# A recommender tower on one core: who copies the last one-hot feature, where the dense input comes in, and when the last tile's gathers may start

## Chip, cores and metric

The kernel runs on one core of a Trainium2 chip. The metric is the device time of one execution in microseconds (us); the time before is the median of three runs.

## What is computed

512 samples, each with one dense vector and 26 embedding vectors of 128 numbers (row `ids[:, f]` of table `f`), give 27 vectors. All dot products of pairs of them go with the dense vector (twice) through a three-layer perceptron:

```python
e = jnp.stack([tbl_0[ids[:, 0]], ..., tbl_25[ids[:, 25]]], axis=1)
all_vecs = jnp.concatenate([dense_proj[:, None, :], e], axis=1)
interactions = jnp.einsum('bnd,bmd->bnm', all_vecs, all_vecs)
interact_flat = interactions[:, rows, cols]          # pairs n < m of 27
z = jnp.concatenate([dense_proj, interact_flat], axis=1)
h = jnp.concatenate([z, r_dense_proj], axis=1)       # 607 wide
h = jnp.maximum(h @ W_top1 + b_top1, 0.0)            # 512
h = jnp.maximum(h @ W_top2 + b_top2, 0.0)            # 256
y = h @ W_top3
```

## The kernel before

The samples form four tiles of 128. The tensor `vec` holds, for each tile and sample, the 27 vectors with the 128 numbers of each along the partitions. It is filled in two ways.

**One-hot features.** Twelve features with tables of 1000 or 1250 rows are looked up by matmul. They form eight rounds, `("hot", 0)` to `("hot", 7)`, of one or two features. Each table comes in whole (`load_tables` on SyncE's queue, `tab_raw`, three slots), beside its ids (`ids_bc`). Pieces of two rows per partition are split by ScalarE into a high part (`tab_hi`, L375) and by VectorE into a low part (`tab_lo`, L468); VectorE also compares ids with row numbers (`hot`, L465). TensorE multiplies both parts (L560, L566) into a bank of `fill_ps`, for all four tiles at once. `piece_used` and `fill_made` are the semaphores that TensorE raises.

**Gathered features.** The other 14 come by 56 indirect DMAs on GpSimd's queue (L352), one per tile and feature, in the batches `("batch", t, i)` of 4, 4, 3 and 3, into eight slots of `gathered`; a batch that reuses a slot waits for the transposes (L586) of the batch eight before it. `AFTER_HOT` holds three early ones until one-hot work has gone far enough. The dense input, `("dense",)`, is loaded by SyncE and transposed in the same way.

A bank of `fill_ps` is copied into `vec` by ScalarE or VectorE (L252 for a one-hot feature, L255 for dense, L259 for a batch); `BY_DVE` says by which.

**Gram.** `("gram", t, u)` is a unit of eight groups of four samples of tile `t`: small matmuls (L600, 64 rows of the trace per unit) into `gram_ps`, two banks. The first unit of all waits until every one-hot feature is copied. ScalarE (L420) and VectorE (L493) take the wanted half of each unit, VectorE transposes the tile (L500). Then `turn`, `l1`, `h1t` and `l2` are the turn to rows, the first layer, its transpose and the second layer of a tile.

`order_of_work` writes out by hand one list, `STEPS`; TensorE, ScalarE and VectorE all walk through it in this order, each doing its share and waiting on semaphores. GpSimd only issues gathers, in order of batches, and SyncE the loads.

Of the kernel before, what the change touches and what calls it, by code (L numbers as in the profile page):

```python
# [25 lines left out]
UNITS = GROUPS // UNIT  # L26
# [12 lines left out]
NH = len(ONEHOT)  # L39
# [11 lines left out]
TSLOTS = 3  # L51
# [3 lines left out]

AFTER_HOT = {(0, 1, 0): 7, (0, 1, 2): 11, (0, 2, 1): 15}

FBANKS = 4

WARM_UPS = 16  # L60
# [15 lines left out]
def order_of_work():  # L76

    def gram(t, *units):
        return [("gram", t, u) for u in units]

    def batch(t, i):
        return [("batch", t, i)]

    def hot(r):
        return [("hot", r)]

    out = hot(0) + hot(1) + hot(2) + [("dense",)] + batch(0, 0) + hot(3) + batch(0, 1) + hot(4)
    out += batch(0, 2) + batch(0, 3) + hot(5) + batch(1, 0) + hot(6) + batch(1, 1) + batch(1, 2)
    out += hot(7) + batch(1, 3) + batch(2, 0) + gram(0, 0, 1, 2, 3) + batch(2, 1) + gram(1, 0) + batch(2, 2)
    out += [("turn", 0)] + gram(1, 1) + [("l1", 0)] + gram(1, 2) + [("h1t", 0)] + batch(2, 3) + gram(1, 3)  # L90
    out += [("l2", 0)] + gram(2, 0) + [("turn", 1)] + batch(3, 0) + gram(2, 1) + [("l1", 1)] + gram(2, 2)
    out += [("h1t", 1)] + batch(3, 1) + gram(2, 3) + [("l2", 1)] + batch(3, 2) + [("turn", 2), ("l1", 2)]
    out += batch(3, 3) + [("h1t", 2)] + gram(3, 0, 1, 2, 3)
    out += [("l2", 2), ("turn", 3), ("l1", 3), ("h1t", 3), ("l2", 3)]
    return out

# [3 lines left out]
FILLS = []  # L100
# [5 lines left out]
FILL_OF = {s: i for i, s in enumerate(FILLS)}  # L106
# [1 line left out]
                               + [("batch", t, i) for t in range(TILES) for i in range(NB)])  # L108
LAST_FILL = [max(i for i, s in enumerate(FILLS) if s[0] != "batch" or s[1] == t) for t in range(TILES)]

BY_DVE = [i >= FILL_OF["fill", NH - 1] for i in range(len(FILLS))]
L2_BANK = FBANKS - 1
LAST_HOT = FILL_OF["fill", NH - 1]

FREED = [b for b in [(LAST_HOT + 1 + k) % FBANKS for k in range(FBANKS)] if b != L2_BANK]
BANK_OF = [i % FBANKS if i <= LAST_HOT else FREED[(i - LAST_HOT - 1) % len(FREED)] for i in range(len(FILLS))]
# [18 lines left out]
def build(nc, ins, out):  # L135
# [4 lines left out]
    with ExitStack() as ctx:  # L140
# [8 lines left out]
        dense = sb("dense", [P, TILES, D], F32)  # L149
# [11 lines left out]
        hot = sb("hot", [P, HOTS, WIDE, TILES * P], F32R)  # L161
# [58 lines left out]
        fill_made = sem("fill_made")  # L220
        dense_turned = sem("dense_turned")
        fill_copied_act = sem("fill_copied_act")
        fill_copied_dve = sem("fill_copied_dve")
        gram_made = sem("gram_made")
# [23 lines left out]
        def fill_copy(copy, step, bank):  # L248

            src = fill_ps[:, bank, :]  # L250
            if step[0] == "fill":
                return copy(vec[:, :, :, FIRST_HOT + step[1]].rearrange("p t (g s) -> p t g s", s=S),  # L252
                            src.rearrange("p (s g t) -> p t g s", t=TILES, s=S))
            if step[0] == "dense":
                return copy(vec[:, :, :, 0].rearrange("p t (g s) -> p t g s", s=S),  # L255
                            src.rearrange("p (t s g) -> p t g s", t=TILES, s=S))
            n = len(BATCHES[step[2]])
            first = FIRST_GATHERED + sum(len(b) for b in BATCHES[:step[2]])
            return copy(vec[:, step[1], :, first:first + n].rearrange("p (g s) n -> p g s n", s=S),  # L259
                        src[:, 0:n * P].rearrange("p (n s g) -> p g s n", n=n, s=S))  # L260
# [26 lines left out]
        @block.sync  # L287
        def _(sp):
            def load_tables(r):

                slot = r % TSLOTS
                if r >= TSLOTS:
                    sp.wait_ge(hot_made, PIECE * (piece(r - TSLOTS, 0) + NK[r - TSLOTS] // PIECE))
                n = len(ROUNDS[r])
                own_ids = ins["ids_hot"][FIRST_OF[r]:FIRST_OF[r] + n, :].rearrange("(o n) q -> o (n q)", o=1)
                sp.dma_start(ids_bc[:, slot, 0:n, :].rearrange("p n q -> p (n q)"),
                             own_ids.to_broadcast([P, n * TILES * P])).then_inc(bc_landed[slot], 16)
                if r >= TSLOTS:
                    sp.wait_ge(tab_lo_made, piece(r - TSLOTS, 0) + NK[r - TSLOTS] // PIECE)
                for k, f in enumerate(ROUNDS[r]):  # L300
                    src = tables[f].rearrange("(p k) d -> p (k d)", p=HP)
                    first = FIRST_PIECES * PIECE * D if r == 0 else 0
                    for a, b in ((0, 112), (112, HP)):
                        sp.dma_start(tab_raw[a:b, slot, k, first:NK[r] * D], src[a:b, first:]) \
                            .then_inc(table_landed[slot], 16)

            sp.dma_start(ids_sb[:], ins["ids"].rearrange("(q t) f -> q t f", t=TILES)).then_inc(ids_landed, 16)
            for r in range(NR):
                load_tables(r)
                if r == TSLOTS - 1:  # L310
                    sp.dma_start(dense[:], ins["r_dense_proj"].rearrange("(q t) d -> q t d", t=TILES)) \
                        .then_inc(dense_landed, 16)
                if r == NR - 2:
                    for k in range(THIRDS):
                        sp.dma_start(w1_raw[:, k, :], ins["w1_pairs"][k]).then_inc(w1_landed[k], 16)
            sp.dma_start(w1_dense[:], W1[0:D, :]).then_inc(dense_w1_landed, 16)
            sp.dma_start(w1_second[:], W1[D + NPAIRS:D + NPAIRS + D, :]).then_inc(dense_w1_landed, 16)
            sp.dma_start(second[:], ins["second"]).then_inc(second_landed, 16)
            sp.dma_start(w2_raw[:], W2.rearrange("(k p) n -> p k n", p=P)).then_inc(w2_landed, 16)
            sp.dma_start(b2_raw[:], ins["b_top2"].rearrange("(a n) -> a n", a=1).to_broadcast([2, HID2])) \  # L320
                .then_inc(b2_landed, 16)
            sp.dma_start(w3_bc[:], ins["W_top3"].rearrange("n o -> o n").to_broadcast([P, HID2])) \
                .then_inc(w3_landed, 16)
            sp.wait_ge(y_made, TILES)
            sp.dma_start(out.rearrange("(q t) o -> q (t o)", t=TILES), y[:]).then_inc(out_written, 16)
            sp.wait_ge(out_written, 16)

        @block.gpsimd
        def _(pool):
            nc.gpsimd.iota(row_id8_i[:], pattern=[[1, 8]], base=0, channel_multiplier=8).then_inc(row_ids_made, 1)  # L330
            nc.gpsimd.iota(row_id10_i[:], pattern=[[1, 10]], base=0, channel_multiplier=10) \
                .then_inc(row_ids_made, 1)
            nc.gpsimd.memset(ident[:], 0.0).then_inc(ident_zeroed, 1)
            pool.wait_ge(ident_zeroed, 1)
            nc.gpsimd.affine_select(out=ident[:], in_=ident[:], compare_op=ALU.not_equal, fill=1.0, base=0,  # L335
                                    pattern=[[-1, P]], channel_multiplier=1).then_inc(ident_made, 1)
            pool.wait_ge(ident_made, 1)
            nc.gpsimd.memset(turned_hi[96:P, :, :, :].bitcast(F32), 1.0).then_inc(bias_rows_set, 1)
            pool.wait_ge(bias_rows_set, 1)
            nc.gpsimd.memset(turned_lo[96:P, :, :, :].bitcast(F32), 0.0).then_inc(bias_rows_set, 1)  # L340
            nc.gpsimd.memset(ones[:].bitcast(F32), 1.0).then_inc(ones_set, 1)
            pool.wait_ge(bias_rows_set, 2)
            pool.wait_ge(ids_landed, 16)
            for t in range(TILES):
                for i in range(NB):
                    n = t * NB + i
                    if n >= GSLOTS:
                        pool.wait_ge(fill_made, FILL_OF["batch", (n - GSLOTS) // NB, (n - GSLOTS) % NB] + 1)
                    for j, f in enumerate(BATCHES[i]):
                        if (t, i, j) in AFTER_HOT:  # L350
                            pool.wait_ge(hot_made, AFTER_HOT[t, i, j])
                        pool.indirect_dma_start(  # L352
                            out=gathered[:, n % GSLOTS, j, :], out_offset=None, in_=tables[f],
                            in_offset=bass.IndirectOffsetOnAxis(ap=ids_sb[:, t, f:f + 1], axis=0),
                        ).then_inc(batch_landed[n % GSLOTS], 16)
# [94 lines left out]
        def _(dve):  # L450
# [6 lines left out]
            for c, (r, i) in enumerate(PIECES):  # L457
# [5 lines left out]
                for k in range(PIECE):  # L463
                    j = PIECE * i + k
# [10 lines left out]
            for k in range(THIRDS):  # L475
                dve.wait_ge(w1_hi_made, k + 1)
                nc.vector.tensor_tensor(w1_lo[:, k, :], w1_raw[:, k, :], w1_hi[:, k, :].bitcast(F32),
                                        ALU.subtract).then_inc(w1_lo_made, 1)

            dve.wait_ge(fill_made, LAST_HOT + 1)  # L480
            fill_copy(nc.vector.tensor_copy, FILLS[LAST_HOT], BANK_OF[LAST_HOT]).then_inc(fill_copied_dve, 1)
            dve.wait_ge(second_landed, 16)
            for step in STEPS:
                kind = step[0]
# [228 lines left out]
```

## Time and profile before

| | us |
|---|---|
| median of 3 runs (lowest to highest) | 142.5 (141.78 to 143.07) |
| profiled execution, its own time | 141.44 |
| its span in the trace | 139.6 |
| TensorE matmul busy | 105.2 (75% of the span) |
| VectorE busy | 80.8 |
| GpSimd busy (56 gathers) | 63.1 |
| ScalarE busy | 46.5 |

1.84 us of the profiled execution lie outside its span. The mean granted TensorE clock is 0.864 of full speed.

### The profile page before, as it was taken

The page shows a single profiled execution, that of the slowest core. Times are in us where ns is not written, and L with a number is a line of the kernel's source. Part 1 is how long each engine was busy: PE and PEld are TensorE (multiplying, and loading weights), DVE is VectorE, ACT ScalarE, POOL GpSimd, SP SyncE. Part 2 cuts the span into 40 slices and gives each one's busy share as a digit, 9 for nine tenths or more (in the row PEclk, how much of TensorE's full clock was granted, in tenths as well). Part 3 has the DMA queues.
Part 4 walks back from the last instruction along what each step waited for, and adds up shares of the span by engine and source line. Part 5 has one row for each costly group of instructions (what it writes and reads, how often), then busy time and mean ns, then how long its engine had stood idle before and what let it go on. Part 6 is the DMA issues. An engine that isn't in the chain of part 4 may idle for free.

```text
span 139.6 us, 3349 instructions
## 1 busy us (share of the span) xinstructions
PE 105.2 (75%) x1428; PEld 80.0 (57%) x1428; DVE 80.8 (58%) x159; ACT 46.5 (33%) x88; POOL 63.1 (45%) x67
## 2 busy tenths in 40 slices
PE   5999999998029200299999994337899999985963
PEld 5655577785017100177888863227668869765742
DVE  5999999993050000897999689002675716442511
ACT  2345568462010000842772850002614213141130
POOL 7678887787778771476082289770000000000000
PEclk9999999999755555558999999655999999999999
DMA  3999999999968991022011020120000000000000
GB/s 67 285 253 288 257 273 266 255 261 243 253 213 125 277 305 42 6 51 56 0 38 40 5 52 21 45 56 19 5 5 5 5 5 5 0 5 5 0 0 1
DMA packets 7087, 14.28 MB, mean 102 GB/s; under 512 B 1993, under 2 KB 3397, under 8 KB 7073
## 3 DMA queue, kind: packets, MB, share of 16 engines
q1 hardware_dynamic: 4972, 10.14, 28.8%
q0 software_dynamic: 1792, 3.67, 10.0%
q10 hardware_dynamic: 308, 0.26, 0.6%
q8 instruction: 11, 0.18, 0.5%
q14 instruction: 4, 0.02, 0.1%
HBM read 14.06 MB, written 0.00 MB: 101 GB/s over the span
## 4 chain that ended last, share of the span: by engine, by line
PE 42%; issue 14%; another core or an unknown queue 13%; ACT 13%; DMA 8%; DVE 6%; SPq 1%; ACTq 1%; DVEq 0%
PE gram_ps L600 9%; DMA tab_raw<-in_tbl 8%; PE fill_ps L560 7%; PE fill_ps L566 6%; ACT vec L252 4%; ACT tab_hi L375 4%; PE l_ps L623 3%; DVE hot L465 2%; PE fill_ps L586 2%; PE l_ps L630 2%; PE l_ps L626 2%; PE l_ps L627 2%; PE fill_ps L653 2%; PE turn_ps L638 2%
## 5 line engine op out<-in xcount | busy, mean ns | idle before, releaser
L352 POOL DMA_INDIRECT gathered<-in_tbl,ids_sb x56 | 60.6, 1082 | 29.7 <-issue 16.3
L465 DVE TENSOR_SCALAR hot<-ids_bc,row_id 125x512 fp32r<-125x512 int16 (+1 forms) x68 | 39.2, 618 | 23.7 <-remote 14.2
L560 PE MATMUL fill_ps<-hot,tab_hi 125*128 125x512 f32 x102 | 36.2, 438 | 19.4 <-ACT vec L252 12.3
L560 PEld LDWEIGHTS fill_ps<-hot,tab_hi 125*128 125x128 f32 x102 | 20.2, 204 | 27.8 <-ACT vec L252 12.7
L566 PE MATMUL fill_ps<-hot,tab_lo 125*128 125x512 f32 x102 | 35.6, 432 | 0.0
L375 ACT CAST tab_hi<-tab_raw 125x256 fp32r<-125x256 f32 (+1 forms) x34 | 17.2, 526 | 39.3 <-remote 15.6
L566 PEld LDWEIGHTS fill_ps<-hot,tab_lo 125*128 125x128 f32 x102 | 19.0, 201 | 6.6 <-issue 1.1
L600 PE MATMUL gram_ps<-vec 128*32 128x27 f32 x1024 | 14.8, 203 | 9.1 <-issue 6.8
L600 PEld LDWEIGHTS gram_ps<-vec 128*32 128x32 f32 x1024 | 12.5, 118 | 12.4 <-issue 11.7
L468 DVE TENSOR_TENSOR tab_lo<-tab_raw,tab_hi 125x256 fp32r<-125x256 f32 (+1 forms) x34 | 18.7, 549 | 1.2 <-issue 0.6
L493 DVE COPY_PREDICATED pairs<-second,gram_ps 128x104 f32<-128x104 int32 x16 | 4.3, 270 | 18.4 <-ACT pairs L420 18.4
L252 ACT COPY vec<-fill_ps 128x512 f32<-128x512 f32 x11 | 11.6, 1128 | 2.8 <-PE fill_ps L566 1.5
L420 ACT COPY pairs<-gram_ps 128x112 f32<-128x112 f32 x16 | 4.0, 252 | 22.5 <-remote 13.0
L586 PE MATMUL fill_ps<-ident,gathered 128*128 128x128 f32 x56 | 9.2, 294 | 0.0
L586 PEld LDWEIGHTS fill_ps<-ident,gathered 128*128 128x128 f32 x56 | 7.4, 153 | 1.1 <-issue 0.2
L259 DVE COPY vec<-fill_ps 128x384 f32<-128x384 f32 (+1 forms) x9 | 5.5, 617 | 2.2 <-PE fill_ps L586 2.2
L528 DVE TENSOR_TENSOR hot<-turn_ps,h1t_hi 128x512 fp32r<-128x512 f32 x4 | 2.8, 692 | 6.3 <-ACT h1t_hi L447 6.3
L441 ACT ACTIVATE h<-l_ps 128x512 f32<-128x512 f32 x4 | 2.4, 597 | 10.8 <-PE l_ps L630 10.8
L626 PE MATMUL l_ps<-w_hi,turned_hi 128*128 128x512 f32 x12 | 5.8, 484 | 0.0
L259 ACT COPY vec<-fill_ps 128x512 f32<-128x512 f32 (+1 forms) x7 | 4.3, 654 | 2.9 <-remote 2.9
L543 PE MATMUL turn_ps<-ident 128*128 128x128 f32 x16 | 3.7, 424 | 1.7 <-POOL ident L335 1.7
L627 PE MATMUL l_ps<-w_lo,turned_hi 128*128 128x512 f32 x12 | 4.7, 395 | 0.0
(54 smaller groups left out, 80.0 us busy)
## 6 DMA issues: line engine op xcount, KB each, us to landing
tab_raw<-in_tbl SPq DMA_DIRECT2D x8, 448.0 KB
tab_raw<-in_tbl SPq DMA_DIRECT2D x3, 560.0 KB
ids_bc<-in_ids_hot SPq DMA_DIRECT2D x4, 256.0 KB
gathered<-in_tbl,ids_sb POOLq DMA_INDIRECT x56
w_raw<-in_w_pairs SPq DMA_DIRECT2D x3, 256.0 KB
ids_bc<-in_ids_hot SPq DMA_DIRECT2D x4, 128.0 KB
w_raw<-in_W_top SPq DMA_DIRECT2D x1, 512.0 KB
tab_raw<-in_tbl SPq DMA_DIRECT2D x8, 52.0 KB
```

What stands on the lines that cost most here:

```text
L252: return copy(vec[:, :, :, FIRST_HOT + step[1]].rearrange("p t (g s) -> p t g s", s=S), src.rearrange("p (s g t) -> p t g s", t=TILES, s=S))
L259: return copy(vec[:, step[1], :, first:first + n].rearrange("p (g s) n -> p g s n", s=S), src[:, 0:n * P].rearrange("p (n s g) -> p g s n" ...
L352: pool.indirect_dma_start(out=gathered[:, n % GSLOTS, j, :], out_offset=None, in_=tables[f], in_offset=bass.IndirectOffsetOnAxis(ap=ids_sb ...
L375: nc.scalar.copy(tab_hi[0:HP, c % PSLOTS, 0:n, :], tab_raw[0:HP, r % TSLOTS, 0:n, PIECE * D * i:PIECE * D * (i + 1)]) \
L465: nc.vector.tensor_scalar(hot[0:HP, (PIECE * c + k) % HOTS, 0:n, :], ids_bc[0:HP, slot, 0:n, :], row_id[0:HP, j:j + 1], None, ALU.is_equal ...
L468: nc.vector.tensor_tensor(tab_lo[0:HP, c % PSLOTS, 0:n, :], tab_raw[0:HP, slot, 0:n, PIECE * D * i:PIECE * D * (i + 1)], tab_hi[0:HP, c % ...
L560: nc.tensor.matmul(into, tab_hi[0:HP, c % PSLOTS, f, k * D:(k + 1) * D], hot[0:HP, (PIECE * c + k) % HOTS, f, :], start=(i == 0 and k == 0 ...
L566: used = nc.tensor.matmul(into, tab_lo[0:HP, c % PSLOTS, f, k * D:(k + 1) * D], hot[0:HP, (PIECE * c + k) % HOTS, f, :], start=False, stop ...
L586: last = nc.tensor.transpose(into[:, j * P:(j + 1) * P], v, ident[:])
L600: last = nc.tensor.matmul(gram_ps[QUAD * s:QUAD * (s + 1), i % GBANKS, g * VECS:(g + 1) * VECS], own, own[:, 0:VECS], start=True, stop=True)
L626: nc.tensor.matmul(l1_ps[:], turned_hi[:, t % 2, k, :], w1_hi[:, k, :], start=False, stop=False)
L627: nc.tensor.matmul(l1_ps[:], turned_hi[:, t % 2, k, :], w1_lo[:, k, :], start=False, stop=False)
```

## The change

Four edits.

- `BY_DVE` begins at `("batch", 2, 0)` in place of the last one-hot feature. So ScalarE copies the last one-hot feature and `("batch", 1, 3)`; the separate copy on VectorE ahead of its walk is gone.
- The dense load stands behind the tables of the fourth round on SyncE's queue, and the dense step behind `hot(3)`.
- The first gather of the last tile waits until TensorE has finished all four gram units of tile 0 (`AFTER_GRAM`); the 13 gathers behind it follow in the queue.
- In `STEPS`, `batch(2, 1)` stands between the second and third gram unit of tile 0, `batch(2, 2)` ahead of `gram(1, 0)`, and `gram(3, 0)` ahead of `h1t` of tile 2.

```diff
+AFTER_GRAM = {(3, 0, 0): UNITS}
...
-    out = hot(0) + hot(1) + hot(2) + [("dense",)] + batch(0, 0) + hot(3) + batch(0, 1) + hot(4)
+    out = hot(0) + hot(1) + hot(2) + batch(0, 0) + hot(3) + [("dense",)] + batch(0, 1) + hot(4)
...
-    out += hot(7) + batch(1, 3) + batch(2, 0) + gram(0, 0, 1, 2, 3) + batch(2, 1) + gram(1, 0) + batch(2, 2)
...
+    out += hot(7) + batch(1, 3) + batch(2, 0) + gram(0, 0, 1) + batch(2, 1) + gram(0, 2, 3) + batch(2, 2)
...
-    out += batch(3, 3) + [("h1t", 2)] + gram(3, 0, 1, 2, 3)
...
+    out += [("turn", 2), ("l1", 2)] + batch(3, 3) + gram(3, 0) + [("h1t", 2)] + gram(3, 1, 2, 3)
...
-BY_DVE = [i >= FILL_OF["fill", NH - 1] for i in range(len(FILLS))]
+BY_DVE = [i >= FILL_OF["batch", 2, 0] for i in range(len(FILLS))]
...
-                if r == TSLOTS - 1:
+                if r == TSLOTS:
                     sp.dma_start(dense[:], ins["r_dense_proj"].rearrange("(q t) d -> q t d", t=TILES)) \
...
+                        if (t, i, j) in AFTER_GRAM:
+                            pool.wait_ge(gram_made, AFTER_GRAM[t, i, j])
...
-            dve.wait_ge(fill_made, LAST_HOT + 1)
-            fill_copy(nc.vector.tensor_copy, FILLS[LAST_HOT], BANK_OF[LAST_HOT]).then_inc(fill_copied_dve, 1)
```

TensorE's queue from the last one-hot matmuls to the first layer of tile 0, before and then after. Here a gram unit counts 32, and `gathered` x7 is batches (1, 3) and (2, 0).

```order
L566 MATMUL fill_ps<-hot,tab_lo 128x512 x2
L586 MATMUL fill_ps<-ident,gathered 128x128 x7
L600 MATMUL gram_ps<-vec 32x27 x128
L586 MATMUL fill_ps<-ident,gathered 128x128 x4
L600 MATMUL gram_ps<-vec 32x27 x32
L586 MATMUL fill_ps<-ident,gathered 128x128 x3
L610 MATMUL turn_ps<-ident,by_sample 126x128 x3
```

```order
L567 MATMUL fill_ps<-hot,tab_lo 128x512 x2
L587 MATMUL fill_ps<-ident,gathered 128x128 x7
L601 MATMUL gram_ps<-vec 32x27 x64
L587 MATMUL fill_ps<-ident,gathered 128x128 x4
L601 MATMUL gram_ps<-vec 32x27 x64
L587 MATMUL fill_ps<-ident,gathered 128x128 x3
L601 MATMUL gram_ps<-vec 32x27 x32
```

The four units of tile 0 are now cut in two by batch (2, 1), and batch (2, 2) stands ahead of the first unit of tile 1.

ScalarE's queue from its last pieces to the first units of tile 0, before and then after (`w_hi` is the last split of the first layer's weights, `pairs` the take of a gram unit):

```order
L375 CAST tab_hi<-tab_raw 125x256 x2
L382 CAST w_hi<-w_raw 128x512
L420 COPY pairs<-gram_ps 128x14x8 x4
L424 CAST hot<-w_raw 128x1024
L426 CAST b_hi<-b_raw 2x256
```

```order
L379 CAST tab_hi<-tab_raw 125x256 x2
L386 CAST w_hi<-w_raw 128x512
L254 COPY vec<-fill_ps 128x512
L261 COPY vec<-fill_ps 128x128x3
L424 COPY pairs<-gram_ps 128x14x8 x4
```

The copies of the last one-hot feature and of batch (1, 3) are ScalarE's now, ahead of the first gram unit.

## Rows read from the trace of the kernel before

**Rows 1.** The page: busy time, share of the span, instructions.
```profile
PE 105.2 (75%) x1428; PEld 80.0 (57%) x1428; DVE 80.8 (58%) x159; ACT 46.5 (33%) x88; POOL 63.1 (45%) x67
```

**Rows 2.** The chain that ended last, around the first gram: start, us, what.
```profile
85.50 0.93 DVE vec L252
...
86.57 0.85 PE gram_ps L600 x43
87.42 0.49 issue
...
94.11 1.10 issue
95.21 2.68 PE gram_ps L600 x165
97.89 0.79 PE fill_ps L586 x4
```

**Rows 3.** Busy time by stretch, instructions in brackets; then clock, DMA share, GB/s.
```profile
69.00:76.00 7.00, 7.00 (x34) 5.81 (x32) 7.00 (x13) 4.07 (x8) 4.24 (x4) 1.00 0.15 39
79.00:86.50 7.50, 5.64 (x28) 4.11 (x27) 6.42 (x14) 3.34 (x8) 6.38 (x4) 1.00 0.12 28
...
87.40:95.20 7.80, 2.40 (x33) 1.60 (x32) 0.03 (x1) 0.00 (x0) 4.90 (x6) 0.54 0.20 53
95.20:97.90 2.70, 2.69 (x176) 2.62 (x176) 0.83 (x3) 0.76 (x3) 0.00 (x0) 0.50 0.03 6
```

**Rows 4.** GpSimd in order of time, the 14 gathers of the last tile.
```profile
69.50 1.17 POOL L352 DMA_INDIRECT gathered<-in_tbl,ids_sb  x1 [4.20 <-PE fill_ps L586]
...
73.64 1.01 POOL L352 DMA_INDIRECT gathered<-in_tbl,ids_sb  x1 [0.30 <-issue]
...
83.19 3.14 POOL L352 DMA_INDIRECT gathered<-in_tbl,ids_sb  x1 [0.30 <-issue]
86.63 0.94 POOL L352 DMA_INDIRECT gathered<-in_tbl,ids_sb  x1 [0.31 <-issue]
...
92.88 0.94 POOL L352 DMA_INDIRECT gathered<-in_tbl,ids_sb  x1 [0.30 <-issue]
```

**Rows 5.** ScalarE in order of time, 81 to 96 us.
```profile
81.67 0.67 ACT L382 CAST w_hi<-w_raw 128x512 fp32r<-128x512 f32 x1
95.35 0.25 ACT L420 COPY pairs<-gram_ps 128x112 f32<-128x112 f32 x1 [13.01 <-remote]
```

**Rows 6.** Groups by line: the copy of a one-hot feature on either engine.
```profile
L252 ACT COPY vec<-fill_ps 128x512 f32<-128x512 f32 x11 | 11.6, 1128 | 2.8 <-PE fill_ps L566 1.5 <-issue 1.1
...
L252 DVE COPY vec<-fill_ps 128x512 f32<-128x512 f32 x1 | 1.0, 1000 | 0.0
```

**Rows 7.** TensorE in order of time: last one-hot matmuls, later and last gram units.
```profile
83.16 0.72 PE L566 MATMUL fill_ps<-hot,tab_lo 125*128 125x512 f32 x2
...
100.71 0.76 PE L600 MATMUL gram_ps<-vec 128*32 128x27 f32 x64
...
122.39 0.49 PE L586 MATMUL fill_ps<-ident,gathered 128*128 128x128 f32 x3
...
123.82 1.31 PE L600 MATMUL gram_ps<-vec 128*32 128x27 f32 x128
125.47 0.94 PE L600 MATMUL gram_ps<-vec 128*32 128x27 f32 x87 [0.34 <-DVE pairs L493]
127.81 0.56 PE L600 MATMUL gram_ps<-vec 128*32 128x27 f32 x41 [1.40 <-issue]
```

**Rows 8.** ScalarE and TensorE in order of time, early stretch.
```profile
18.40 1.14 ACT L375 CAST tab_hi<-tab_raw 125x512 fp32r<-125x512 f32 x2 [1.58 <-DMA tab_raw<-in_tbl]
...
19.49 0.60 PE L586 MATMUL fill_ps<-ident,dense 128*128 128x128 f32 x4
...
21.58 1.18 ACT L255 COPY vec<-fill_ps 128x512 f32<-128x512 f32 x1
...
40.68 15.54 another core or an unknown queue
```

More of the change, by code:

```diff
@@ L85, in hot @@
         return [("hot", r)]
-    out = hot(0) + hot(1) + hot(2) + [("dense",)] + batch(0, 0) + hot(3) + batch(0, 1) + hot(4)
+    out = hot(0) + hot(1) + hot(2) + batch(0, 0) + hot(3) + [("dense",)] + batch(0, 1) + hot(4)
     out += batch(0, 2) + batch(0, 3) + hot(5) + batch(1, 0) + hot(6) + batch(1, 1) + batch(1, 2)
-    out += hot(7) + batch(1, 3) + batch(2, 0) + gram(0, 0, 1, 2, 3) + batch(2, 1) + gram(1, 0) + batch(2, 2)
-    out += [("turn", 0)] + gram(1, 1) + [("l1", 0)] + gram(1, 2) + [("h1t", 0)] + batch(2, 3) + gram(1, 3)
-    out += [("l2", 0)] + gram(2, 0) + [("turn", 1)] + batch(3, 0) + gram(2, 1) + [("l1", 1)] + gram(2, 2)
-    out += [("h1t", 1)] + batch(3, 1) + gram(2, 3) + [("l2", 1)] + batch(3, 2) + [("turn", 2), ("l1", 2)]
-    out += batch(3, 3) + [("h1t", 2)] + gram(3, 0, 1, 2, 3)
+    out += hot(7) + batch(1, 3) + batch(2, 0) + gram(0, 0, 1) + batch(2, 1) + gram(0, 2, 3) + batch(2, 2)
+    out += gram(1, 0) + [("turn", 0)] + gram(1, 1) + [("l1", 0)] + gram(1, 2) + [("h1t", 0)] + batch(2, 3)
+    out += gram(1, 3) + [("l2", 0)] + gram(2, 0) + [("turn", 1)] + batch(3, 0) + gram(2, 1) + [("l1", 1)]
+    out += gram(2, 2) + [("h1t", 1)] + batch(3, 1) + gram(2, 3) + [("l2", 1)] + batch(3, 2)
+    out += [("turn", 2), ("l1", 2)] + batch(3, 3) + gram(3, 0) + [("h1t", 2)] + gram(3, 1, 2, 3)
     out += [("l2", 2), ("turn", 3), ("l1", 3), ("h1t", 3), ("l2", 3)]
```

## The prediction

> **What bounds the kernel now.** I began with the busy times [rows 1]: TensorE has matmuls for 105.2 of 139.6 us, VectorE for 80.8, and no engine is full, so the time hangs on waits and I went to the chain of waits. Around the first gram it shows the longest loss behind the start-up [rows 2]: the first unit waits for VectorE's copy of the last one-hot feature (0.93 on the chain), starts at 86.57, runs for 0.85, and then comes "issue", time in which TensorE waits for nothing that is recorded, again and again until 95.21. Only then do the last 165 gram rows run in 2.68. The stretches say it more sharply [rows 3]: from 87.4 to 95.2 TensorE begins 33 gram matmuls, 4.2 per us; from 95.2 to 97.9 it begins 176, 65 per us, at the same half clock (0.54 and 0.50). So the clock isn't the cause. I call 87.4 to 95.2 the crawl. It costs the whole core, since ScalarE sits idle for 13.01 before its take of the first unit [rows 5].
>
> What runs beside the crawl are gathers [rows 4]: six are issued from 86.63 to 92.88, 1.25 apart, the last one ends at 93.82, and TensorE is free 1.39 later. The crawl begins 0.8 behind the first of the six. DMA is busy for only 0.20 of the stretch. Before that, gathers ran beside TensorE without harm, but there it needed little: 34 matmuls in 7 us from 69 to 76, 28 in 7.5 us from 79 to 86.5 [rows 3]. That is 4 to 5 per us, about the pace of the crawl. I take the rows to mean this: while gathers of this kind are in flight, TensorE gets through some 4 matmuls per us; one-hot work doesn't feel it, gram work does.
>
> **The change part by part.**
>
> *The last one-hot copy.* The last one-hot matmuls end at 83.16 + 0.72 = 83.88 [rows 7]. VectorE comes to the copy only behind its split of the first layer's weights. ScalarE is idle from 81.67 + 0.67 = 82.34 [rows 5], and its copy takes 1.13 against 1.00 [rows 6]. So the copy ends at about 85.1 and gram starts at about 85.2 in place of 86.57: **1.4 us gained**. Batch (1, 3), moved too, stands behind it and is first needed by tile 1. At worst this is worth 0, if something else holds the first unit.
>
> *The dense input.* 256 KB move behind the fourth round's tables, so ScalarE's wait of 1.58 for them at 18.40 gets shorter; ScalarE's copies of dense (1.18 for the larger, at 21.58) move behind the fourth round, and on SyncE's queue one issue comes behind that round's. What hides all of it is the stop that follows, in which the chain rests for 15.54 from 40.68 on something that isn't recorded [rows 8]. Neither copy is that stop. I take 0, and for the range 1 us to either side, as much as the wait that gets shorter. If that cover were gone, the edit would gain at most those 1.58.
>
> *The gate.* The first gather of the last tile was issued at 69.50, and the 14 ended with the one at 92.88 [rows 4]. Now all of them wait for four gram units. Behind the gate stand only these gathers; who waits for them are the batches of tile 3, the last of which TensorE transposes at 122.39 [rows 7]. For the first gram I then take the last one, which has no gathers beside it: 256 rows from 123.82 to 127.81 + 0.56 = 128.37, so 4.55, with a pause of 1.40 of its own [rows 7]. With the four transposes of batch (2, 1) inside (4 x 0.49 / 3 = 0.65), the first gram ends at 85.2 + 4.55 + 0.65 = 90.4, against 97.89 before [rows 2].
>
> Then the gate opens, and 14 gathers go out back to back. Six of them held TensorE until 95.21 - 86.63 = 8.58, which is 6 x 1.25 + 1.1. Fourteen hold it for 14 x 1.25 + 1.1 = 18.6, to **109.0**. Now gram units of tile 1 are what stands there. TensorE runs freely for the first 0.8 us (about batch (2, 2) and most of a unit of 64) and then for 17.8 us at 33 / 7.8 = 4.2 per us, which is 75 more. That is 3 + 64 + 3 + the greater part of the next unit: at 109.0 the kernel stands where it stood at 101.5, the end of the second unit of tile 1 (100.71 + 0.76) [rows 7]. **109.0 - 101.5 = 7.5 us lost**, with the 1.4 of the copy and the faster first gram already in it. That the gathers are late otherwise costs nothing: the last lands about 14 us ahead of its transposes, which move back too.
>
> The runtime page of the Trainium skill (Runtime: NRT & Kernel Launch, "Instruction fetch mechanics") says that instructions come in blocks of 16 KiB and that crossing into a new one is mostly hidden. The pause of 1.40 in the last gram disagrees with "mostly hidden" at gram pace; a crawl of many short stops doesn't look like it.
>
> *The order.* Batch (2, 1) between the units and batch (2, 2) ahead of tile 1 move seven transposes, under 0.2 us each, by a few us within TensorE's own queue: 0. Gram (3, 0) ahead of `h1t` of tile 2 could fill a short wait, but it needs VectorE's copy of the batch transposed at 122.39, and the 1.40 pause behind takes up what it gains: 0, from 0.6 gained to 0.4 lost.
>
> Sum: 141.44 + 7.5 = 148.9 for the profiled execution (139.6 of span and 1.84 around it). The median of the runs is 1.06 above that execution, so I forecast **150.0**. The bounds: if the gathers are 1.38 apart, as from 69.50 to 73.64 beside a busy VectorE [rows 4], 1.8 us more; if TensorE's raised semaphores come late as well (ScalarE's take of the first unit came only at 95.35), little on top; if the slow pace is somewhat better beside other work, 2 less. With the dense edit's 1, that is 147 to 152.
>
> **The rivals.**
>
> *The crawl goes and doesn't come back* (the other side). The gathers may hurt only while the other engines are idle: in the crawl VectorE is busy for 0.03 and ScalarE for 0.00 [rows 3], and in the stretches without harm both were at work. If tile 1's work keeps them busy, the gain is 1.4 + (97.89 - 86.57 - 4.55) = 8.2, less about 1 for a pause like the 1.40 that now comes sooner: 142.5 - 7.2 = **135.3**, 134 to 138. For it speaks that a gather took 3.14 at 83.19 beside VectorE, so the two do get in each other's way. Against it: crawling starves the other engines, so they are idle because TensorE is. It decides at the pace: over the 18.6 us TensorE must keep clearly more than half of its work.
>
> *The gathers are not the cause.* Then the crawl stays at the first gram, wherever the gathers are, and only the 1.4 of the copy remains: **141.1**. The gathers start at about 96.5 and end before 116, still ahead of 122.39. For it: 0.20 of DMA is little, and no semaphore links the matmuls of a unit to a gather. Against it: both ends of the crawl lie at the ends of the run of gathers.
>
> The SBUF page of the Trainium skill (SBUF — State Buffer, "SBUF: two separate sides") says that an engine's access and a DMA's cannot slow each other, and that TensorE never waits on anyone there. By that rule this rival holds. It speaks of SBUF ports alone; whether something else links the two no row shows.
>
> *In between.* Gathers slow the gram units but not the layers' wide matmuls, VectorE's work spreads them, and what the first gram gains is lost at tile 1: **142.5**, 140 to 145.
>
> **How the numbers follow.** Forecast 0.48; crawl gone 0.27; not the cause 0.13; in between 0.12. One per cent, 1.4 us, is about what a measurement of this kernel can tell from no change. Faster by more: 0.27, half of the second, a quarter of the third: 0.36. Slower by more: 0.48 and 0.03, so 0.51. Within: 0.13. Both signs hold much, so the range must reach to the gone crawl: 134.3 to 152; the forecast's own range is 147 to 152.
>
> **What the profile after would show.** Right: gram starts at about 85.2 behind ScalarE's copy; 256 rows of it in under 5.5 us with one or two pauses; the first gather of the last tile at about 90.4, then 14 in 17.5 us, beside them idle "issue" time of TensorE among gram rows of tile 1 at 4 to 5 per us, and full pace from about 109. Wrong: gram units of 0.76 beside those gathers (crawl gone), or few rows per us before the first of them (not the cause). The stop from 40.68 should end where it did, within 1 us; if it moves by several us, the dense edit was mispriced and the sum is off by that.

## The result, and the profile after

The changed kernel takes **153.65 us** (median of 10 runs, 152.43 to 155.34), the kernel before 142.79 (10 runs, 141.78 to 143.64). The ratio is 1.076, with a 95% interval of 1.071 to 1.081: slower by 10.9 us, where I had forecast 150.0, 7.5 slower. The direction and the place are as forecast; the time lies 1.65 us above the range. Here and below, medians are of all runs, while the ratios and their intervals leave out each run that lies more than 1.5% above the fastest of its kernel. The profiled execution took 153.27 us, its span 151.5. In the changed kernel's code the lines stand 1 to 4 further down: gram units are L601 (L600), transposes L587, gathers L356, the layer's matmuls L624 to L631.

The page, as in [rows 1]: TensorE is busy for 3 us more and the span is 12 us longer.

```profile
PE 108.3 (71%) x1428; PEld 80.7 (53%) x1428; DVE 79.7 (53%) x157; ACT 48.0 (32%) x90; POOL 60.0 (40%) x67
```

The chain that ended last, from the first gram on, which answers to [rows 2]:

```profile
83.83 1.08 ACT vec L254
85.04 1.30 PE gram_ps L601 x81
86.35 0.59 PE fill_ps L587 x4
86.94 0.72 PE gram_ps L601 x52
87.65 1.44 issue
89.09 0.71 PE gram_ps L601 x48
...
90.81 0.34 issue
91.15 0.32 PE gram_ps L601 x5
...
101.59 1.82 issue
103.41 0.33 PE gram_ps L601 x3
...
109.29 1.21 issue
110.49 0.74 PE gram_ps L601 x34
111.23 2.01 PE l_ps L624 x2
```

The first gram starts at 85.04 behind ScalarE's copy and is done at 89.80 with one pause of 1.44: the crawl of before is gone from here. At 90.81 it begins again, among the units of tile 1, and it ends only at 110.49.

GpSimd in order of time, as in [rows 4]: the first and the last of the 14 gathers behind the gate; they are 1.25 apart. The profile puts the first one's wait down to the transposes at L587, since they end last (90.28); what the code waits for is the last gram unit of tile 0, done at 89.80.

```profile
90.58 0.94 POOL L356 DMA_INDIRECT gathered<-in_tbl,ids_sb  x1 [25.78 <-PE fill_ps L587]
...
106.81 0.94 POOL L356 DMA_INDIRECT gathered<-in_tbl,ids_sb  x1 [0.30 <-issue]
```

The stretches, with the columns of [rows 3]:

```profile
90.90:97.00 6.10, 2.98 (x30) 1.74 (x31) 0.89 (x2) 0.44 (x2) 4.58 (x6) 0.52 0.19 47
97.00:104.00 7.00, 1.45 (x15) 1.03 (x16) 0.00 (x0) 0.00 (x0) 5.48 (x6) 0.50 0.23 56
104.00:110.40 6.40, 0.87 (x5) 0.45 (x5) 0.27 (x1) 0.25 (x1) 2.84 (x4) 0.50 0.15 41
110.40:116.20 5.80, 5.71 (x50) 3.72 (x50) 2.48 (x5) 0.73 (x2) 0.00 (x0) 0.60 0.00 0
116.20:124.00 7.80, 7.80 (x288) 6.45 (x288) 4.65 (x11) 2.67 (x7) 0.00 (x0) 1.00 0.02 4
```

Two things are to be read here. In the crawl TensorE begins 30 matmuls in 6.1 us, then 15 in 7, then 5 in 6.4: 4.9, 2.1 and 0.8 per us. The pace isn't constant, it falls. And behind the crawl the clock stays at half (1.2 GHz) for a while: from 110.40 to 116.20 the mean is 0.60. What stands there is the first layer of tile 0, whose matmuls are long. The same matmul takes 0.63 at half clock and 0.40 behind it:

```profile
113.46 0.63 PE L628 MATMUL l_ps<-w_lo,turned_hi 128*128 128x512 f32 x1
...
115.14 0.40 PE L628 MATMUL l_ps<-w_lo,turned_hi 128*128 128x512 f32 x1
```

ScalarE in order of time, which answers to [rows 5] and [rows 8]: the end of the early stop, the copy of the last one-hot feature, and its take of the first unit of tile 1.

```profile
56.61 1.14 ACT L379 CAST tab_hi<-tab_raw 125x512 fp32r<-125x512 f32 x2 [7.18 <-remote]
...
83.83 1.07 ACT L254 COPY vec<-fill_ps 128x512 f32<-128x512 f32 x1 [1.58 <-PE fill_ps L567]
...
108.39 0.25 ACT L424 COPY pairs<-gram_ps 128x112 f32<-128x112 f32 x1 [17.05 <-remote]
```

The first unit of tile 1 has all its 64 rows in the record by 93.68, and the turn behind it begins at 93.61; ScalarE takes it only at 108.39, 14.7 us later and 0.64 behind the end of the last gather. Before, the first unit of all had its 64 rows by 89.73 and was taken at 95.35, 5.6 later. So while gathers are out, TensorE is slow to begin matmuls, and what waits for their results goes on late too. The profile models the ends of matmuls, so it can't tell whether they finish late or only the signal comes late.

### The profile page after: what moved, and what is told of

Read it like the earlier page. It is cut to its first block, busy times and chain, and to the rows that moved or that the text cites. A ratio compares the mean times of both kernels' runs of the same rounds, so it can differ in the third digit from the quotient of the medians.

```text
span 151.5 us, 3349 instructions
## 1 busy us (share of the span) xinstructions
PE 108.3 (71%) x1428; PEld 80.7 (53%) x1428; DVE 79.7 (53%) x157; ACT 48.0 (32%) x90; POOL 60.0 (40%) x67
## 4 chain that ended last, share of the span: by engine, by line
PE 51%; issue 19%; DVE 10%; another core or an unknown queue 8%; ACT 6%; DMA 3%; ACTq 1%; DVEq 0%
PE fill_ps L567 11%; PE fill_ps L561 10%; PE gram_ps L601 9%; DVE hot L469 6%; PE fill_ps L587 3%; PE l_ps L624 3%; DMA tab_raw<-in_tbl 3%; DVE tab_lo L472 3%; PE l_ps L627 2%; PE l_ps L628 2%; ACT vec L254 2%; PE l_ps L631 2%; PE fill_ps L654 2%; PE turn_ps L639 2%
## 5 line engine op out<-in xcount | busy, mean ns | idle before, releaser
L356 POOL DMA_INDIRECT gathered<-in_tbl,ids_sb x56 | 57.5, 1026 | 46.8 <-PE fill_ps L587 25.8
L601 PE MATMUL gram_ps<-vec 128*32 128x27 f32 x1024 | 16.2, 198 | 18.6 <-issue 17.8
L601 PEld LDWEIGHTS gram_ps<-vec 128*32 128x32 f32 x1024 | 12.8, 112 | 23.4 <-issue 22.8
L254 ACT COPY vec<-fill_ps 128x512 f32<-128x512 f32 x12 | 12.8, 1118 | 4.3 <-PE fill_ps L567 3.1
L587 PE MATMUL fill_ps<-ident,gathered 128*128 128x128 f32 x56 | 8.4, 275 | 0.0
L587 PEld LDWEIGHTS fill_ps<-ident,gathered 128*128 128x128 f32 x56 | 6.7, 142 | 1.0 <-issue 0.2
L627 PE MATMUL l_ps<-w_hi,turned_hi 128*128 128x512 f32 x12 | 6.8, 570 | 0.0
L261 DVE COPY vec<-fill_ps 128x512 f32<-128x512 f32 (+1 forms) x8 | 5.1, 631 | 2.2 <-PE fill_ps L587 2.2
L624 PE MATMUL l_ps<-w_dense,dense_t 128*128 128x512 f32 x8 | 5.2, 743 | 0.0
L628 PE MATMUL l_ps<-w_lo,turned_hi 128*128 128x512 f32 x12 | 5.2, 435 | 0.0
```

The costliest lines, as they stand in the source:

```text
L356: pool.indirect_dma_start(out=gathered[:, n % GSLOTS, j, :], out_offset=None, in_=tables[f], in_offset=bass.IndirectOffsetOnAxis(ap=ids_sb ...
L587: last = nc.tensor.transpose(into[:, j * P:(j + 1) * P], v, ident[:])
L601: last = nc.tensor.matmul(gram_ps[QUAD * s:QUAD * (s + 1), i % GBANKS, g * VECS:(g + 1) * VECS], own, own[:, 0:VECS], start=True, stop=True)
L624: nc.tensor.matmul(l1_ps[:], dense_t[:, t, :], w1_dense[:], start=True, stop=False)
L627: nc.tensor.matmul(l1_ps[:], turned_hi[:, t % 2, k, :], w1_hi[:, k, :], start=False, stop=False)
```

## The experiments

Three sets of runs, each on one chip, with the kernel before beside it. Its medians there were 140.14 (e1 to e4; 138.36 to 143.37), 142.98 (e5 to e9; 140.34 to 143.48) and 140.40 (e10 to e13; 138.20 to 142.83). The second set has no ratios; there I compare lowest with lowest too.

### Which edit costs, and what in it

**e1_no_gate**, the change without its gate:

```diff
-AFTER_GRAM = {(3, 0, 0): UNITS}
+AFTER_GRAM = {}
```

> The changed kernel without the gate on the last tile's gathers, all else as changed. Gathers are the cause of the crawl: it comes back to the first gram (some 8 us at about 4 gram matmuls per us, ending with the last gather near 94 us), and none at tile 1; 142.8 less the 1.4 of the earlier copy, so 141 to 142.5. Order, dense or the copy are the cause of the loss: it stays near 153.

141.92 us (140.94 to 143.83), ratio 1.016 (0.995 to 1.038): the loss is gone, and whether the rest of the change gains or loses isn't decided. TensorE in order of time has the crawl back at the first gram, while gathers go out until 92.63, and none at tile 1:

```profile
83.94 0.85 PE L601 MATMUL gram_ps<-vec 128*32 128x27 f32 x77 [0.48 <-ACT vec L254]
85.18 0.34 PE L601 MATMUL gram_ps<-vec 128*32 128x27 f32 x14 [0.39 <-issue]
...
93.92 1.96 PE L601 MATMUL gram_ps<-vec 128*32 128x27 f32 x127 [0.23 <-issue]
```

**e2_gate_only**, the kernel before with the gate alone:

```diff
+AFTER_GRAM = {(3, 0, 0): UNITS}
...
+                        if (t, i, j) in AFTER_GRAM:
+                            pool.wait_ge(gram_made, AFTER_GRAM[t, i, j])
```

> The kernel before with the gate alone. Gate is the cause: the first gram runs at full pace, TensorE crawls beside 14 gathers at tile 1, and the time is 153 to 155. The other edits are the cause: near 143.

153.32 us (152.88 to 154.16), ratio 1.100 (1.085 to 1.114). The gate alone makes the whole loss. TensorE is free at 110.30, where the changed kernel has 110.49:

```profile
110.30 0.68 PE L604 MATMUL gram_ps<-vec 128*32 128x27 f32 x33 [0.53 <-issue]
```

**e3_no_last_gathers**, the change without the 14 gathers of the last tile (no loads in their place).

```diff
...
-            for t in range(TILES):
+            for t in range(TILES - 1):
```

> The changed kernel, in which the 14 gathers of the last tile are left out (tile 3 uses the rows that lie in the slots, so that part of the computation is missing). Gathers are the cause: no crawl anywhere, first gram ends near 90 and the rest follows without a stop: 134 to 136. Something in TensorE's own code at these places is the cause: a crawl is left at tile 0 or 1, 141 or more.

136.26 us (133.93 to 137.39), ratio 0.980 (0.963 to 0.996); what is left out is the lookup of tile 3's gathered features. No crawl anywhere; a unit of tile 1 takes what a free unit takes:

```profile
89.89 0.76 PE L601 MATMUL gram_ps<-vec 128*32 128x27 f32 x64
```

So the gathers are the cause, and in the changed kernel they cost some 17 us (153.65 - 136.26, on different chips). The next two put the same number of bytes back in another form.

**e4_plain_loads**, 14 plain loads of the same size on SyncE's queue behind the same gate, in place of the gathers:

```diff
+            sp.wait_ge(gram_made, UNITS)
...
+                    sp.dma_start(gathered[:, n % GSLOTS, j, :], tables[f][P * t:P * (t + 1), :]) \
...
```

> The changed kernel, in which the last tile's 14 gathers are 14 plain loads of the same size (128 rows of 512 bytes each) on SyncE's queue behind the same gate (other rows than the ids ask for, so tile 3's lookup is left out). The moved bytes are the cause: TensorE crawls beside them as before, some 150. The indirect DMA that GpSimd issues is the cause: no crawl, 134 to 137.

134.47 us (133.75 to 134.87), ratio 0.962 (0.951 to 0.974): no crawl. The loads go out from 88.68 to 97.45, and beside them a unit of tile 1 runs freely:

```profile
89.05 0.76 PE L613 MATMUL gram_ps<-vec 128*32 128x27 f32 x64
```

**e6_gpsimd_plain**, the same plain loads, issued by GpSimd from its own queue:

```diff
+                        if t == TILES - 1:
+                            pool.dma_start(gathered[:, n % GSLOTS, j, :], tables[f][P * t:P * (t + 1), :]) \
...
```

> The changed kernel, in which the last tile's 14 gathers are plain loads of the same size that GpSimd issues behind the same gate (other rows than the ids ask for, so tile 3's lookup is left out). What hurts is that GpSimd makes the transfer's descriptors: TensorE crawls as in the changed kernel, 150 or more. What hurts is the indirect form alone: 134 to 137.

133.69 us (131.54 to 136.02), against 142.98 of the kernel before on that chip (lowest with lowest 8.8 less). GpSimd and TensorE in order of time, then a stretch:

```profile
89.97 7.48 POOL L357 DMA_DIRECT2D gathered<-in_tbl  x14 [24.95 <-PE fill_ps L591]
```

```profile
89.77 0.76 PE L605 MATMUL gram_ps<-vec 128*32 128x27 f32 x64
...
92.40 0.76 PE L605 MATMUL gram_ps<-vec 128*32 128x27 f32 x64
```

```profile
89.90:97.40 7.50, 6.32 (x210) 4.53 (x207) 4.21 (x10) 2.72 (x7) 7.43 (x14) 1.00 0.37 108
```

DMA is busier here (0.37, 108 GB/s) than in any stretch of the crawl (0.23 and 56 at most), and so is GpSimd, but TensorE runs 210 matmuls at full clock. The page of this run also counts the same packets and bytes on the software queue as that of the changed kernel (with the 14 gathers left out, in e3, it is 1344):

```profile
q0 software_dynamic: 1792, 3.67, 10.4%
```

So neither the bytes, nor the queue and its packets, nor a busy GpSimd makes the crawl; what is left is what a gather has and these loads have not. That is more than one thing: its rows come from scattered places, named by ids, and each gather stands 1.25 from the next where the loads are 0.53 apart. No run separates these. I call them together the indirect form.

**e5_vector_busy**, the change with 24 chained adds of 128x512 on VectorE ahead of its first unit of tile 1, for the rival by which gathers hurt only beside idle engines:

```diff
+                    if i == UNITS:
+                        for k in range(24):
...
+                            nc.vector.tensor_tensor(w1_second[:], w1_dense[:], w1_dense[:], ALU.add) \
...
```

> The changed kernel with 24 further adds of 128x512 on VectorE (0.7 us each, some 16 us, their result unused), put ahead of its part of the first gram unit of tile 1, so that it is busy beside the held gathers. Gathers hurt only beside idle engines: the two gram units of tile 1 (128 matmul rows) run within 3 us of the gate's opening. Gathers hurt whatever VectorE does: some 4 rows per us or fewer from about 91 us on. The time itself says nothing, since the adds hold up VectorE's own part.

149.76 us, one run. The stretches of the crawl:

```profile
91.00:97.00 6.00, 3.48 (x44) 2.13 (x41) 5.76 (x10) 0.57 (x2) 4.78 (x5) 0.52 0.13 37
97.00:103.00 6.00, 2.67 (x41) 1.75 (x41) 5.73 (x9) 0.73 (x2) 4.78 (x5) 0.50 0.19 53
```

With VectorE busy for 11.5 of 12 us the crawl is there all the same: as far as VectorE goes, that rival falls (ScalarE had little work here either). But the pace holds at 41 to 44 in 6 us, where the changed kernel falls from 30 to 5, and the kernel with 24 useless adds is faster than the changed one by its single run (149.76; the changed kernel's lowest is 152.43). Gathers stand 1.45 apart here. VectorE's work spreads the gathers and seems to keep the pace up. One run on another chip is not enough to call the size shown.

This run also shows wide matmuls beside gathers, which go out until 110.66. The layer begins at 103.69, and its first eight matmuls follow each other without a pause until 108.32, each as long as at half clock without gathers; only then comes one pause of 1.68.

```profile
107.69 0.63 PE L633 MATMUL l_ps<-w_lo,turned_hi 128*128 128x512 f32 x1
```

### How the price depends on place and number

**e10_short_gate**, the change with the gate in front of the ninth gather of the last tile:

```diff
-AFTER_GRAM = {(3, 0, 0): UNITS}
+AFTER_GRAM = {(3, 2, 0): UNITS}
```

> The changed kernel with the wait moved from the first to the ninth gather of the last tile, so that 6 gathers stand behind it in place of 14. If each gather in flight costs TensorE's gram work its 1.25 us wherever it lies, the 6 run from about 90.6 to 97.8, gram work stands until about 99, and the time is that of the kernel before less 1 to 2 us: the crawl is moved, not made longer (140.5 to 142 beside 142.8). If a gather costs more beside tile 1 than beside the first gram, it is slower than before: at the 1.0 us per gather that the 14 cost more than the six did, 145 or more.

141.03 us (139.87 to 142.97), ratio 1.012 (1.005 to 1.019): neither of the two, slower than before by 1.7 us. TensorE in order of time shows a part of it:

```profile
97.51 0.93 PE L601 MATMUL gram_ps<-vec 128*32 128x27 f32 x50 [1.09 <-issue]
98.37 2.08 PE L624 MATMUL l_ps<-w_dense,dense_t 128*128 128x512 f32 x2
...
103.68 0.76 PE L601 MATMUL gram_ps<-vec 128*32 128x27 f32 x64
```

The crawl of six gathers is moved, not longer: from the first gather at 88.99 to its end at 97.51 it is 8.5 us, before 8.6. The first layer starts at 98.37. But the layer now stands right behind the crawl, while the clock is still at 0.50, and takes 103.68 - 98.37 = 5.3 us. In e11 below, without a gate, a free stretch of gram rows stands in between, the layer starts later, at 99.92, and needs 103.03 - 99.92 = 3.1. Against e11 it is 1.55 ahead when the layer starts, and 0.65 behind when the layer ends, of the 1.3 by which the two spans differ in the end (139.2 and 137.9).

**e11_copy_alone**, the kernel before with the edit of `BY_DVE` and the copy alone:

```diff
-BY_DVE = [i >= FILL_OF["fill", NH - 1] for i in range(len(FILLS))]
+BY_DVE = [i >= FILL_OF["batch", 2, 0] for i in range(len(FILLS))]
...
```

> The kernel before with one part of the change: ScalarE copies the last one-hot feature and batch (1, 3). Forecast's term: gram starts 1.4 us sooner. But if the gathers set when the crawl ends (at the last gather's landing, about 95.2), a sooner start of the gram gains nothing but the few rows that come before it: 0 to 0.5 us. With the term whole: 1.4 us faster.

139.47 us (138.59 to 141.15), ratio 0.986 (0.975 to 0.997): faster, by 1.4% or 2.0 us, with an interval from 0.4 to 3.5 us. That doesn't decide between the whole term (1.4) and a part of it. The trace does better. Ahead of the crawl 76 rows now run freely, where it was 50, and the crawl then ends with the gathers as before:

```profile
84.58 0.85 PE L598 MATMUL gram_ps<-vec 128*32 128x27 f32 x76 [0.48 <-ACT vec L252]
...
94.53 1.94 PE L598 MATMUL gram_ps<-vec 128*32 128x27 f32 x125 [0.50 <-issue]
```

The one-hot rounds end at 83.33 in this profile and at 83.88 before, so I count from there: the gram starts 1.25 later (before 2.69), which is the 1.4 of the term, and ends 13.1 later (before 14.0). At the end of the first gram 0.9 of the 1.4 is left. The end of the gathers swallows a part of it, not all.

### Looking for a faster kernel

Gathers run from early on and reach into the first gram, and the long stop from 40 to 56 us [rows 8] also lies in a run of back-to-back gathers. Both could be spared by placing gathers elsewhere.

**e8_tile2_held**, the kernel before with one more hold, in front of the third tile's gathers:

```diff
-AFTER_HOT = {(0, 1, 0): 7, (0, 1, 2): 11, (0, 2, 1): 15}
+AFTER_HOT = {(0, 1, 0): 7, (0, 1, 2): 11, (0, 2, 1): 15, (2, 0, 0): 42}
```

> The kernel before with tile 2's gathers (the 29th on) held until the 21st one-hot piece is made on VectorE. Gathers in flight also cause the long stop from 41 to 56 us, in which raised semaphores of TensorE come late: the stop ends some 8 us earlier, near 46 to 50, and the time falls to 133 to 138. The stop has another cause (table loads, the order of rounds): it ends near 56 and the time stays within 2 us of before, or rises by a microsecond or two.

138.99 us (138.74 to 142.28) against 142.98; lowest with lowest 1.6 less. ScalarE's wait in the stop is shorter by ten: it goes on at 45.48, where before it was 56.30.

```profile
45.48 1.66 ACT L375 CAST tab_hi<-tab_raw 125x512 fp32r<-125x512 f32 x3 [4.98 <-remote]
```

But this isn't the same point of the one-hot work: from there to the gram it takes 85.57 - 45.48 = 40.1 us, before 86.57 - 56.30 = 30.3. The gram starts 1.0 sooner, not 10.8, and the crawl is there as before. The forecast that the time falls with the stop (133 to 138) missed.

**e9_ten_slots**, the kernel before with ten slots of `gathered` (the second part of the dense weights shares the place of `h1`) and a hold at (2, 2, 0), so that the last gathers end before the gram:

```diff
-GSLOTS = 8
+GSLOTS = 10
...
```

> The kernel before with ten slots for gathered batches in place of eight (the second dense weight lies in the space of h1) and the 37th gather on held until the 21st one-hot piece is made, so that no more gathers than before stand ahead of 56 us. All 56 should then be issued by about 84 us, ahead of the first gram unit. Gathers are the cause of the crawl: it is gone, 134 to 137. Something else: near 142.

142.12 us (142.04 to 144.26) against 142.98, but lowest with lowest 1.7 more: no gain. The last gather ends at 89.17, and then the gram has no crawl, one pause of 1.60:

```profile
92.86 2.60 PE L600 MATMUL gram_ps<-vec 128*32 128x27 f32 x201 [1.92 <-DVE vec L252]
97.07 0.96 PE L600 MATMUL gram_ps<-vec 128*32 128x27 f32 x55 [1.60 <-issue]
```

But it starts at 92.86, 6.3 later than before. The gathers go on at 55.60 here (before at 57.42), and the stop has two parts (14.33 and 5.68 of ScalarE's waits, until 59.69).

**e12_held_and_copy** is e8 with the copy of e11.

> The kernel before with the copy on ScalarE and the hold of the third tile's first gather until VectorE's 42nd comparison, as in the run of the hold alone (4 us faster than before). If the end of the gathers sets the end of the crawl, the copy adds nothing to it: 139. If the start of the gram counts, 137.5.

139.14 us (137.81 to 140.68), ratio 0.984 (0.974 to 0.995). That is e11 again (139.47): the hold adds nothing that can be seen on this chip. The 4 us that I had taken from e8's medians aren't borne out.

**e13_held_copy_slots** is e12 with ten slots and the hold at 38 in place of 42.

> As the run before this one, but with ten slots for gathered batches (the second part of the dense weights shares h1's place) and the hold until comparison 38 in place of 42. If gathers beside gram rows are the whole cost and a hold around 40 is enough to shorten the early stop, the last gather lands before or just as the gram starts and the crawl is gone: 134 to 136. If the earlier release brings the early stop back, or the gathers still reach into the gram: 139 or more.

142.35 us (142.09 to 143.77), ratio 1.013 (1.002 to 1.024): slower. The gram has no crawl, but two stops of ScalarE stand early on, and the gram starts at 93.54.

```profile
48.98 0.62 ACT L375 CAST tab_hi<-tab_raw 125x512 fp32r<-125x512 f32 x1 [12.09 <-issue]
64.33 0.62 ACT L375 CAST tab_hi<-tab_raw 125x512 fp32r<-125x512 f32 x1 [14.73 <-remote]
```

So e9 and e13 have the same outcome: time saved at the gram is lost in the one-hot rounds. One-hot work, which I took to be immune, seems not to be so in a long run of gathers: where the run of back-to-back gathers ends at 42.92 (e8), 52.88 (before), 53.19 (e9) and 61.23 (e13), ScalarE goes on at 45.48, 56.30, 53.39 and 64.33. That is a pattern; no run leaves these gathers out. The fastest kernel that computes the whole, by its ratio to the kernel before, is e11, level with e12: the change without its gate, its order and its dense edit.

## Why the prediction was right, and where it was wrong

**The cause and the direction: right.** I took gathers in flight for what holds TensorE. e3 shows it (no gathers, no crawl), e2 that the gate alone makes the loss. "The gathers are not the cause" falls with e3, "the crawl goes and doesn't come back" with the changed kernel itself and e5. "In between" falls by its time (140 to 145), though two of its conditions are seen in e5: VectorE's work spreads the gathers, and wide matmuls hardly feel them. In the changed kernel VectorE had hardly any work in the crawl, since it waits for TensorE.

A further rival, which I had set aside only by its look, is that the stops of the crawl are fetches of instructions. The page of the changed kernel speaks against it:

```profile
q8 instruction: 11, 0.18, 0.5%
q14 instruction: 3, 0.02, 0.1%
```

These are 14 packets in the whole execution (15 before), and the crawl from 90.81 on has 17 pauses.

The Trainium skill (SBUF — State Buffer, "SBUF: two separate sides") says that transfers can't slow an engine's access. As far as bytes go, the runs agree: 108 GB/s beside the gram in e6 and no slower matmul. The gathers slow TensorE all the same, so something other than bytes through these ports links them.

**The copy: right at the start of the gram.** 85.2 forecast, 85.04 measured. The start alone proves little: e2, in which VectorE still makes this copy, starts at 85.07, because its one-hot rounds end 1.5 sooner. Counted from the end of the last one-hot matmuls, it is 85.04 - 83.79 = 1.25 against 86.57 - 83.88 = 2.69 before (2.69 in e2 too): 1.4 gained.

```profile
83.07 0.72 PE L567 MATMUL fill_ps<-hot,tab_lo 125*128 125x512 f32 x2
```

In a kernel whose crawl stays at the first gram, the time gains 2.0 (0.4 to 3.5) and the end of the gram 0.9 (e11).

**The dense input: right, as far as one trace tells.** I took 0. The early stop ends at 56.61 (56.30 before). It wasn't tried alone.

**The first gram: right.** Forecast to end at 90.4; it ended at 89.80, with one pause of 1.44 where I had counted the 1.40 of the last gram. That such a pause is a fetch of instructions, as the prediction has it, no run shows.

**The gate: its mechanism was right, three sizes in it were off.** This is the step that failed: the 7.5 for the gate, in which the end and the pace of the crawl were mis-sized and the clock behind it had no term. I had 18.6 us of crawl until 109.0, with 75 rows done, and so the state of 101.5. The path of the second unit of tile 1 shows the sum: it ends at 110.49 + 0.74 = 111.23, and was at 101.47 before, so 9.8 lost there in place of 7.5, and the layer behind it loses 1.9 more.

- *Its end.* 110.49, not 109.0: 1.5. The last gather ends at 107.75, as forecast within 0.2, and TensorE is free 2.74 later, where I had taken the 1.39 of before.
- *Its pace.* I carried the mean of a short crawl, 33 in 7.8 us, over 17.8 us. It is 50 in 19.5, since the pace falls (4.9, 2.1, 0.8 per us). The rows left undone, 35, ran in 0.74. Before showed a sign of it, in that the pauses near the end of its crawl were 1.10 and those at the start 0.49 [rows 2]; I read the mean over them.
- *The clock behind it.* No term of mine. The first layer of tile 0 takes 116.24 - 111.23 = 5.0 in place of 104.62 - 101.47 = 3.15, so 1.9 more. In e10 and e2, where the layer also stands right behind the crawl, it takes 5.3 and 5.6. Before, the rows behind the crawl were short gram rows, which feel half the clock less: 125 in 1.94 us (e11) against 128 in 1.31 at full clock [rows 7] is 1.5 times as long for each, while a step of the layer goes from 0.23 to 0.43. And the clock was at full when the layer began.

7.5 + 1.5 + 0.7 + 1.9 = 11.6, and the profiled executions differ by 153.27 - 141.44 = 11.8. The range ended at 152 since I had allowed 1.8 for gathers further apart and "little" for all else; the three misses together are 4.1. The miss by the median, 3.65, flatters the sum: I had put the median 1.06 above the profiled execution, and it was 0.38 above, so by the profiled execution the miss is 153.27 - 148.9 = 4.4. The 0.7 between them is luck. For the late signals I had put "little on top". On ScalarE's side they have no price that the profile shows: it has split the turn of tile 0 at 110.53 + 0.48 = 111.01, before TensorE comes to the layer. Whether late signals are also what holds TensorE itself isn't shown.

**The order: right in size, by the trace.** I took 0, at worst 0.4 lost. From the last transposes to the last layer's first matmul the changed kernel needs 142.27 - 133.86 = 8.41, before 130.45 - 122.39 = 8.06: 0.35 lost. TensorE stands idle ahead of gram (3, 0). The profile names no releaser, but VectorE copies the batch from 134.39 to 134.95, and the unit starts 0.1 later:

```profile
135.05 0.74 PE L601 MATMUL gram_ps<-vec 128*32 128x27 f32 x64 [0.70 <-issue]
```

Behind the pause of the last gram the clock can fall, which costs more. In e1 this pause was 1.52:

```profile
126.15 0.56 PE L601 MATMUL gram_ps<-vec 128*32 128x27 f32 x40 [1.52 <-issue]
```

```profile
127.00:130.00 3.00, 3.00 (x16) 3.00 (x16) 1.46 (x3) 0.00 (x0) 0.00 (x0) 0.52 0.02 5
```

From the start of the work behind the last gram to the end of the last tile's first layer e1 takes 133.48 - 126.64 = 6.84 us, e11 131.83 - 126.56 = 5.27: 1.6 more, from one profile of each. But this can't be laid to the order. The clock stays at full in e10, which has the new order and a longer pause (1.56), and it falls in e12, which has the old order and a shorter one (1.36). First e10, then e12, behind the last gram:

```profile
128.00:131.00 3.00, 3.00 (x19) 2.34 (x20) 2.01 (x5) 0.72 (x2) 0.00 (x0) 1.00 0.02 5
```

```profile
126.30:129.00 2.70, 2.70 (x13) 2.70 (x14) 1.22 (x2) 0.00 (x0) 0.00 (x0) 0.50 0.03 6
```

Why e1, which holds e11's copy, isn't faster than before is open; the new order was never tried alone.

**What stays open.** By what path an indirect gather holds up TensorE's queue and its signals is not shown; that plain loads of the same size, queue and packets do not is. Whether the scattered rows or the reading of ids does it was not tried. Why the pace falls in a long crawl, and whether VectorE's work is what keeps it up in e5, stays open too.

## What to carry to other kernels

A wait that moves disturbing work from one stage to another pays only if the second stage feels it less; price the disturber by its number and by what stands in its new place, not only by what it costs where it is now. Here each indirect gather beside many small matmuls costs about 1.2 us: (153.65 - 136.26) / 14. Don't carry a mean pace from a short disturbance to one twice as long: split it into its first and last part and see whether it falls. And ask what stands right behind a long, nearly idle stretch of TensorE, since here it ran at half the clock: short work paid little for that, wide matmuls paid 1.9 us.

## What the runs showed of the hardware

- Indirect gathers issued by GpSimd slow TensorE's start of small matmuls to between 4.9 and 0.8 per us for as long as they are out (about 7 per us beside a busy VectorE, e5), while plain loads of the same size do not, neither from SyncE nor from GpSimd (e4, e6).
- What waits for TensorE goes on late in that time: ScalarE took a unit 5.6 us behind its last recorded row before, and 14.7 in the changed kernel.
- Wide matmuls (128x512) at half clock followed each other beside gathers for 4.6 us without a pause (e5, one run).
- GpSimd issues a plain load of 64 KB in 7.48 / 14 = 0.53 us, an indirect gather every 1.25 (every 1.45 beside VectorE's adds in e5).
- Without gathers the first gram still has a pause in about the same place: 1.44 in the changed kernel, 1.17 in e3, 0.53 in e10, and 1.40 in the last gram before [rows 7]. Its cause is not shown.
- The clock does not rise with the end of the crawl. TensorE had begun 50 matmuls in some 20 us and was busy without a gap from 110.49 on; these stretches were still granted half (1.2 GHz) and then full clock (2.4 GHz):

```profile
113.40:115.10 1.70, 1.70 (x5) 1.34 (x4) 0.15 (x1) 0.00 (x0) 0.00 (x0) 0.51 0.00 0
115.10:116.20 1.10, 1.10 (x9) 0.60 (x8) 0.00 (x0) 0.00 (x0) 0.00 (x0) 1.00 0.00 0
```
